# One TensorE queue, ten transposes: from runs of eight and two to single ones between 512-column matmuls

## The chip, the core and the metric

The kernel is one program on one core of a Trainium2 chip. Its time is device microseconds (us), the median of the runs shown. TensorE (PE, its weight loads PEld) multiplies, VectorE (DVE) and ScalarE (ACT) work elementwise, GpSimd (POOL) issues gathers and does a little elementwise work, SyncE (SP) issues plain transfers. Each engine takes its own instructions in the order in which they are written, and semaphores hold an engine back until another has done something.

## What is computed

A graph layer over 1250 nodes of width 512 and 20000 edges, followed by a layer of experts. The part that matters here is the work per edge:

```python
src, dst = (edge_index[0], edge_index[1])
edge_feat = jnp.concatenate([x[src], x[dst], edge_attr], axis=-1)
h = mish(edge_feat @ W1 + b1)
messages = mish(h @ W2 + b2)
agg = jax.ops.segment_sum(messages, dst, num_segments=x.shape[0])
...
```

Each row of `x` is first normalised; `mish(x)` is `x * tanh(softplus(x))`. After it come the node update, a normalisation and the experts' layer, which the change does not touch.

## The kernel before

A prologue multiplies the node table by the first two parts of `W1`, so that `x[src] @ W1a` and `x[dst] @ W1b` are rows of two tables in memory. It also orders the edges into tiles of 128. The edge loop (`edge_phase`) then handles the tiles in pairs, 83 of them, in a software pipeline that is written out in full: in step `s`, each engine does something for several pairs at once. TensorE's code gives them letters: `p = s` (first linear layer), `n = s + 1` (transposing the edge attributes of the next pair), `r = s - 1` and `g = s - 2` (second linear layer), `m = s - 4` (summing messages into nodes).

What one pair goes through:

- GpSimd gathers rows of the source table into `gath` (L698) and adds rows of the target table to them (L705). It does this two pairs ahead of TensorE's step, and waits for `gath_read`, which TensorE raises when it has read a slot.
- TensorE transposes the pair's edge attributes into PSUM (two transposes, L893, semaphore `eaT_ps`); ScalarE copies them out (L745, `eaT_hi`); VectorE computes the low-order rest of the same data (L777, `eaT_lo`).
- TensorE transposes the gathered rows into the PSUM tile `ps_1` with eight transposes (`gathered_bank`, L832), four for each of two PSUM banks, and adds the edge attributes' product to them with eight matmuls of 256 columns (L866, L867). The last of these raises `lin1_ps`.
- ScalarE takes the exponential (L729, `exp1`); VectorE adds one to it (L809); further steps give `h`, split into a high part `hTh` and a low part `hTl` (L802, L814).
- TensorE multiplies by `W2` in matmuls of 512 columns: for each half `j` of the pair a bias and eight with `hTh` (`hi_tile`), and four with `hTl` (`lo_tile`). All of these but the bias have the line of the helper `lin2`, L837.
- The messages are split likewise (L822; L797 on VectorE, L713 on GpSimd). TensorE sums them by node with four matmuls of 512 columns (L878, L879) into the other half of `ps_1`, and VectorE adds the sums to `agg` in two instructions (`add_sums`, L770, semaphore `summed`), one for each half. Each of them first loads the number of the node block into a register (L765).

Three waits of TensorE matter. The eight gathered transposes stand behind `both_gath` and `eaT_lo`. The second four of them also wait for `summed`, because an older pair's sums lie in the same bank until `add_sums(o, 1)` has read them. The `hTl` matmuls wait for `h_lo`. On VectorE, step `s` begins with L777, then `add_sums(o, 1)`; in the middle come L809, whose wait is for `exp1`, and right behind it `add_sums(m, 0)`.

Of the kernel before, what the change touches and what calls it, by code (L numbers as in the profile page):

```python
# [20 lines left out]
P = 128  # L21
# [3 lines left out]
KC = HID // P  # L25
# [584 lines left out]
def edge_phase(nc, T):  # L610
    W2h, W2l, Wch, Wcl = T["W2h"], T["W2l"], T["Wch"], T["Wcl"]
    ident, minus_r, bias_r, half_col, iota_n = T["ident"], T["minus_r"], T["bias_r"], T["half_col"], T["iota_n"]
# [3 lines left out]
    IN, GA, A2, E2 = 4, 3, 3, 2 * P  # L616

    ctx, sems = ExitStack(), []
    with ctx:
        def sb(name, shape, dt=F32):  # L620
            return ctx.enter_context(nc.sbuf_tensor(name, shape, dt))

        def sem(name):
            sems.append(nc.alloc_semaphore(name))
            return sems[-1]

        idx_sl = sb("idx_sl", [P, IN, 2, 3], I32)
        ea_sl = sb("ea_sl", [P, IN, 2, 2 * EDIM])
        eaT = sb("eaT", [2 * EDIM, 2, E2], F32R)
        gath = sb("gath", [P, GA, 2, HID])  # L630
        act1 = sb("act1", [P, 2, KC, E2])
        act2 = sb("act2", [P, A2, 2, HID])
        hTh = sb("hTh", [P, 2, KC, E2], F32R)
        hTl = sb("hTl", [P, 2, KC, E2], F32R)
# [5 lines left out]
        ps_1 = ctx.enter_context(nc.psum_tensor("ps_1", [P, 2, KC, E2], F32))  # L640
# [9 lines left out]
        S = {n: sem("e_" + n) for n in names}  # L650
# [4 lines left out]
        def exists(p):  # L655
            return 0 <= p < PAIRS

        def loaded(sem_of_slot, n, p, per_pair):
            return sem_of_slot[p % n], (p // n + 1) * per_pair

        def sums(p):
            return ps_1[:, (p + 1) % 2].rearrange("p d e -> p (d e)").rearrange("p (j n) -> p j n", j=2)
# [6 lines left out]
        @block.sync  # L669
        def _(sp):  # L670
            for s in range(FIRST, LAST + 1):
                p = s + 5
                if exists(p):
                    k = p % IN
                    if p >= IN:
                        sp.wait_ge(*loaded(both_gath, GA, p - IN, 32))
                        sp.wait_ge(S["eaT_ps"], p - IN + 1)
                        sp.wait_ge(S["dst_ready"], p - IN + 1)
                    for j in range(2):
                        first = sp.value_load(start_i[0:1, p * 2 + j:p * 2 + j + 1], min_val=0, max_val=EDGES)  # L680
                        sp.dma_start(idx_sl[:, k, j, :], idx_scr[bass.ds(first, P), :]).then_inc(idx_in[k], 16)
                        for half in range(2):
                            sp.dma_start(ea_sl[:, k, j, half * EDIM:(half + 1) * EDIM], ea_scr[bass.ds(first, P), :]).then_inc(ea_in[k], 16)
                if s == PAIRS - 3:
                    sp.wait_ge(*loaded(both_gath, GA, PAIRS - 1, 32))
                    sp.dma_start(w_raw[:], T["W3"].rearrange("(k p) n -> p k n", p=P)).then_inc(S["w3_in"], 16)
# [139 lines left out]

        @block.tensor
        def _(pe):
            def gathered_bank(p, bank):
                for d in (2 * bank, 2 * bank + 1):  # L830
                    for j in range(2):
                        ins = nc.tensor.matmul(ps_1[:, p % 2, d, j * P:(j + 1) * P], lhsT=gath[:, p % GA, j, d * P:(d + 1) * P], rhs=ident[:],  # L832
                                               is_transpose=True, start=(d == 2 * bank and j == 0), stop=False, skip_group_check=True)
                return ins

            def lin2(p, j, d, part, weights, last=False):
                return nc.tensor.matmul(ps_2[:, p % 2, j, :], part[:, p % 2, d, j * P:(j + 1) * P], weights[:, d, :], start=False, stop=last)  # L837

            def hi_tile(p, j):
                nc.tensor.matmul(ps_2[:, p % 2, j, :], minus_r[:], bias_r[:, 1, :], start=True, stop=False)  # L840
                for d in range(KC):
                    lin2(p, j, d, hTh, W2h)
                    lin2(p, j, d, hTh, W2l)

            def lo_tile(p, j):
                for d in range(KC):
                    ins = lin2(p, j, d, hTl, W2h, d == KC - 1)
                return ins

            for s in range(FIRST, LAST + 1):  # L850
                p, n, r, g, m = s, s + 1, s - 1, s - 2, s - 4
                if exists(g):
                    hi_tile(g, 0)
                if exists(p):
                    pe.wait_ge(*loaded(both_gath, GA, p, 32))
                    pe.wait_ge(S["eaT_lo"], p + 1)
                    gathered_bank(p, 0)
                    if p >= 5:
                        pe.wait_ge(S["summed"], (p - 4) * 2)
                    gathered_bank(p, 1).then_inc(S["gath_read"], 1)  # L860
                if exists(g):
                    pe.wait_ge(S["h_lo"], g + 1)
                    lo_tile(g, 0)
                if exists(p):
                    for d in range(KC):
                        nc.tensor.matmul(ps_1[:, p % 2, d, :], Wch[:, d * P:(d + 1) * P], eaT[:, p % 2, :], start=False, stop=False, skip_group_check=True)  # L866
                        ins = nc.tensor.matmul(ps_1[:, p % 2, d, :], Wcl[:, d * P:(d + 1) * P], eaT[:, p % 2, :], start=False, stop=True, skip_group_check=True)  # L867
                    ins.then_inc(S["lin1_ps"], 1)
                if exists(g):
                    lo_tile(g, 1).then_inc(S["lin2_ps"], 1)  # L870
                if exists(m):
                    pe.wait_ge(S["onehot_ready"], m + 1)
                    pe.wait_ge(S["msg_lo0_ready"], m + 1)
                    pe.wait_ge(S["msg_lo1_ready"], m + 1)
                    pe.wait_ge(S["h_ready"], min(m + 4, PAIRS))
                    o = sums(m)
                    for j in range(2):
                        nc.tensor.matmul(o[0:NE, j, :], onehot[:, m % 2, j, :], msg_hi[:, m % 2, j, :], start=True, stop=False)  # L878
                        ins = nc.tensor.matmul(o[0:NE, j, :], onehot[:, m % 2, j, :], msg_lo[:, m % 2, j, :], start=False, stop=True)  # L879
                    ins.then_inc(S["sum_ps"], 1)  # L880
                if exists(r):
                    if r >= 2:
                        pe.wait_ge(S["msg_ready"], r - 1)
                    pe.wait_ge(S["h_hi"], r + 1)
                    hi_tile(r, 1)
                if exists(n):
                    pe.wait_ge(*loaded(ea_in, IN, n, 64))
                    if n >= 2:
                        pe.wait_ge(S["h_ready"], n - 1)
                    if n >= 5:  # L890
                        pe.wait_ge(S["summed"], (n - 5) * 2 + 1)
                    for j in range(2):
                        ins = nc.tensor.transpose(ps_1[:, n % 2, 0, j * P:(j + 1) * P], ea_sl[:, n % IN, j, :], ident[:])  # L893
                    ins.then_inc(S["eaT_ps"], 1)
            pe.wait_ge(S["w3_lo"], 2 * KC)

    nc.clear_and_free_semaphores(sems)
# [875 lines left out]
```

## Time and profile before

| | |
|---|---|
| median of the runs | 1304.73 us |
| profiled execution, first to last instruction | 1304.1 us |
| of it, the edge loop (first to last exponential of the first layer) | 139.7 to 905.1 us |
| TensorE busy over the span | 86% |
| VectorE, ScalarE, GpSimd busy over the span | 76%, 67%, 56% |

The profile shows one execution of the program; its own time is the span of 1304.1 us and the 0.6 us by which the median is longer lie around it or between runs. Shares of busy time over the span mix the prologue, the edge loop, the node phase and the experts; inside the loop all of them are higher. Matmuls overlap in TensorE's pipeline, so that a matmul's recorded duration is longer than the distance to the next one; the distances between starts tell the pace.

### The profile page before, as it was taken

Reading aid. Unit: us, or ns where it says so; the run is one execution under the profiler, and the core shown is the slowest. Engines: PE = TensorE matmul, PEld = TensorE weight load, DVE = VectorE, ACT = ScalarE, POOL = GpSimd, SP = SyncE. Lnnn points to the kernel's source line nnn. Section 1 sums busy time; section 2 is a strip of 40 time slices with the busy share of each in tenths; the row PEclk is TensorE's granted clock in tenths of the full one; section 3 lists DMA queues with packets and bytes.
Section 4 is the critical chain, followed back from the end, with each engine's and each line's share of the span. In section 5 each row is a group of like instructions: output and inputs, shape, how many; then the busy total and the mean of one; then the engine's idle time right before and its main releaser. Section 6 shows DMA issues by size and latency. Waiting matters only on the chain. (4 is left out here: it accounts for less than half of the span.)

```text
span 1304.1 us, 21085 instructions
## 1 busy us (share of the span) xinstructions
PE 1121.5 (86%) x5823; PEld 912.0 (70%) x5824; DVE 986.5 (76%) x1793; ACT 875.0 (67%) x1061; POOL 734.9 (56%) x589
## 2 busy tenths in 40 slices
PE   0993699999999999999999999999479985679972
PEld 0762577888887888888888888888357764568851
DVE  2931389999999999999999999999737776643373
ACT  1310499999999999999999999999435441433340
POOL 1331677787877777777877778773211210744310
PEclk9997799999999999999999999999679995689965
DMA  5443766666666666676666666664010112634452
GB/s 149 161 164 87 154 131 127 127 127 129 126 126 127 126 130 126 128 128 128 126 129 127 130 126 126 126 123 105 16 50 26 46 48 90 193 106 115 126 188 84
DMA packets 137306, 153.49 MB, mean 118 GB/s; under 512 B 79293, under 2 KB 87884, under 8 KB 137129
## 3 DMA queue, kind: packets, MB, share of 16 engines
q0 software_dynamic: 40912, 101.69, 37.1%
q1 hardware_dynamic: 96281, 50.65, 14.8%
q8 instruction: 42, 0.69, 0.2%
q14 instruction: 55, 0.45, 0.1%
q10 hardware_dynamic: 16, 0.02, 0.0%
HBM read 141.73 MB, written 15.66 MB: 121 GB/s over the span
## 5 line engine op out<-in xcount | busy, mean ns | idle before, releaser
L698 POOL DMA_INDIRECT gath<-src_table,idx_sl x166 | 223.8, 1348 | 147.7 <-PE ps L832 86.5
L705 POOL DMA_INDIRECT gath<-dst_table,idx_sl x166 | 273.2, 1645 | 50.4 <-issue 50.4
L837 PE MATMUL ps<-W2h,hTh 128*128 128x512 f32 x664 | 263.0, 396 | 0.0
L837 PE MATMUL ps<-W2l,hTh 128*128 128x512 f32 x664 | 262.9, 396 | 0.0
L837 PE MATMUL ps<-W2h,hTl 128*128 128x512 f32 x664 | 188.5, 405 | 0.0
L713 POOL TENSOR_TENSOR msg_lo<-act,msg_hi 128x512 fp32r<-128x512 f32 x83 | 153.0, 1843 | 34.1 <-DVE msg_hi L822 34.1
L770 DVE TENSOR_TENSOR agg<-agg,ps 125x512 f32 x166 | 114.0, 687 | 58.2 <-issue 44.1
L837 PEld LDWEIGHTS ps<-W2l,hTh 128*128 128x128 f32 x664 | 125.1, 188 | 29.4
L837 PEld LDWEIGHTS ps<-W2h,hTh 128*128 128x128 f32 x664 | 125.5, 189 | 26.3
L729 ACT ACTIVATE act<-ps 128x1024 f32<-128x1024 f32 x83 | 85.2, 1027 | 72.8 <-issue 46.9
L832 PE MATMUL ps<-ident,gath 128*128 128x128 f32 x664 | 103.7, 282 | 29.0 <-DMA gath<-dst_table,idx_sl 14.9
L837 PEld LDWEIGHTS ps<-W2h,hTl 128*128 128x128 f32 x664 | 113.0, 189 | 15.5
L832 PEld LDWEIGHTS ps<-ident,gath 128*128 128x128 f32 x664 | 77.5, 142 | 58.3 <-DVE agg L770 26.6
L805 DVE SCALAR_TENSOR_TENSOR act<-act,ps 128x1024 f32<-128x1024 f32 x83 | 100.6, 1212 | 2.4 <-issue 1.3
L782 DVE SCALAR_TENSOR_TENSOR act<-act,ps 128x1024 f32<-128x1024 f32 x83 | 100.8, 1214 | 2.1 <-ACT act L748 2.1
L814 DVE TENSOR_TENSOR hTl<-act,hTh 128x1024 fp32r<-128x1024 f32 x83 | 101.0, 1217 | 0.0
L740 ACT ACTIVATE act<-act,half_col 128x1024 f32<-128x1024 f32 x83 | 95.8, 1154 | 2.7
L754 ACT ACTIVATE act<-act,half_col 128x1024 f32<-128x1024 f32 x83 | 95.6, 1152 | 2.7
L738 ACT ACTIVATE act<-act 128x1024 f32<-128x1024 f32 x83 | 88.1, 1062 | 3.8 <-DVE act L809 2.7
L757 ACT ACTIVATE act<-act 128x1024 f32<-128x1024 f32 x83 | 88.1, 1062 | 2.6
L751 ACT ACTIVATE act<-act 128x1024 f32<-128x1024 f32 x83 | 87.0, 1049 | 3.5 <-DVE act L817 3.5
L748 ACT ACTIVATE act<-act 128x1024 f32<-128x1024 f32 x83 | 87.4, 1054 | 0.0
(315 smaller groups left out, 2580.7 us busy)
## 6 DMA issues: line engine op xcount, KB each, us to landing
f_w_raw<-in_L_ffn_w_dram SPq DMA_DIRECT2D x32, 512.0 KB, 4.7
ea_sl<-ea_scr SPq DMA_DIRECT2D x332, 32.0 KB
ea_scr<-in_edge_attr_dram POOLq DMA_DIRECT2D x1, 5000.0 KB
w_raw<-in_L_gnn_W_dram SPq DMA_DIRECT2D x3, 1024.0 KB, 18.7
idx_sl<-idx_scr SPq DMA_DIRECT2D x166, 1.5 KB
gath<-src_table,idx_sl POOLq DMA_INDIRECT x166
gath<-dst_table,idx_sl POOLq DMA_INDIRECT x166
x_raw<-in_x_dram SPq DMA_DIRECT2D x5, 500.0 KB
```

Source lines behind the costliest of these rows:

```text
L698: pool.indirect_dma_start(out=gath[:, k, j, :], out_offset=None, in_=src_table[:, :], in_offset=bass.IndirectOffsetOnAxis(ap=idx_sl[:, p % ...
L705: pool.indirect_dma_start(out=gath[:, k, j, :], out_offset=None, in_=dst_table[:, :], in_offset=bass.IndirectOffsetOnAxis(ap=idx_sl[:, p % ...
L713: nc.gpsimd.tensor_tensor(msg_lo[:, p % 2, 1], act2[:, p % A2, 1], f32(msg_hi[:, p % 2, 1]), ALU.subtract).then_inc(S["msg_lo1_ready"], 1)
L738: nc.scalar.activation(a1, a1, ACT.Square).then_inc(S["sq1"], 1)
L740: nc.scalar.activation(a1, a1, ACT.Ln, bias=half_col[:], scale=0.5).then_inc(S["ln1"], 1)
L754: nc.scalar.activation(a2, a2, ACT.Ln, bias=half_col[:], scale=0.5).then_inc(S["ln2"], 1)
L770: nc.vector.tensor_tensor(row, row, sums(p)[0:NB, j, :], ALU.add).then_inc(S["summed"], 1)
L782: nc.vector.scalar_tensor_tensor(out=h, in0=h, scalar=1.0, in1=ps_1[:, r % 2], op0=ALU.subtract, op1=ALU.mult).then_inc(S["h_ready"], 1)
L805: nc.vector.scalar_tensor_tensor(out=a3, in0=a3, scalar=1.0, in1=ps_2[:, f % 2], op0=ALU.subtract, op1=ALU.mult).then_inc(S["msg_ready"], 1)
L814: nc.vector.tensor_tensor(hTl[:, r % 2], h, f32(hTh[:, r % 2]), ALU.subtract).then_inc(S["h_lo"], 1)
L832: ins = nc.tensor.matmul(ps_1[:, p % 2, d, j * P:(j + 1) * P], lhsT=gath[:, p % GA, j, d * P:(d + 1) * P], rhs=ident[:], is_transpose=True ...
L837: return nc.tensor.matmul(ps_2[:, p % 2, j, :], part[:, p % 2, d, j * P:(j + 1) * P], weights[:, d, :], start=False, stop=last)
```

## The change

Only TensorE's code in the edge loop is written in another order. No instruction is added or removed, and no semaphore. `hi_tile` and `lo_tile` are taken apart: the first four gathered transposes stand one by one behind the last four `hTh` matmuls of the tile `(g, 0)`, the other four behind its four `hTl` matmuls, and the two attribute transposes behind the last two `hTh` matmuls of the tile `(r, 1)`. The waits go with the first matmul of each such group: `both_gath` and `eaT_lo` now stand in front of four `hTh` matmuls, and `summed` beside `h_lo` in front of the first `hTl` matmul.

```diff
@@ -826,48 +826,59 @@
 
         @block.tensor
         def _(pe):
-            def gathered_bank(p, bank):
-                for d in (2 * bank, 2 * bank + 1):
-                    for j in range(2):
-                        ins = nc.tensor.matmul(ps_1[:, p % 2, d, j * P:(j + 1) * P], lhsT=gath[:, p % GA, j, d * P:(d + 1) * P], rhs=ident[:],
-                                               is_transpose=True, start=(d == 2 * bank and j == 0), stop=False, skip_group_check=True)
-                return ins
+            def gathered(p, n):
+                d, j = n // 2, n % 2
+                return nc.tensor.matmul(ps_1[:, p % 2, d, j * P:(j + 1) * P], lhsT=gath[:, p % GA, j, d * P:(d + 1) * P], rhs=ident[:],
+                                        is_transpose=True, start=(n % 4 == 0), stop=False, skip_group_check=True)
+
+            def attributes(n, j):
+                return nc.tensor.transpose(ps_1[:, n % 2, 0, j * P:(j + 1) * P], ea_sl[:, n % IN, j, :], ident[:])
 
             def lin2(p, j, d, part, weights, last=False):
                 return nc.tensor.matmul(ps_2[:, p % 2, j, :], part[:, p % 2, d, j * P:(j + 1) * P], weights[:, d, :], start=False, stop=last)
 
-            def hi_tile(p, j):
+            def bias_2(p, j):
                 nc.tensor.matmul(ps_2[:, p % 2, j, :], minus_r[:], bias_r[:, 1, :], start=True, stop=False)
-                for d in range(KC):
-                    lin2(p, j, d, hTh, W2h)
-                    lin2(p, j, d, hTh, W2l)
-
-            def lo_tile(p, j):
-                for d in range(KC):
-                    ins = lin2(p, j, d, hTl, W2h, d == KC - 1)
-                return ins
+
+            def hi_part(p, j, d):
+                lin2(p, j, d, hTh, W2h)
+                lin2(p, j, d, hTh, W2l)
 
             for s in range(FIRST, LAST + 1):
                 p, n, r, g, m = s, s + 1, s - 1, s - 2, s - 4
                 if exists(g):
-                    hi_tile(g, 0)
+                    bias_2(g, 0)
+                    hi_part(g, 0, 0)
+                    hi_part(g, 0, 1)
                 if exists(p):
                     pe.wait_ge(*loaded(both_gath, GA, p, 32))
                     pe.wait_ge(S["eaT_lo"], p + 1)
-                    gathered_bank(p, 0)
-                    if p >= 5:
-                        pe.wait_ge(S["summed"], (p - 4) * 2)
-                    gathered_bank(p, 1).then_inc(S["gath_read"], 1)
+                for q in range(4):
+                    d, weights = 2 + q // 2, (W2h, W2l)[q % 2]
+                    if exists(g):
+                        lin2(g, 0, d, hTh, weights)
+                    if exists(p):
+                        gathered(p, q)
+                if exists(p) and p >= 5:
+                    pe.wait_ge(S["summed"], (p - 4) * 2)
                 if exists(g):
                     pe.wait_ge(S["h_lo"], g + 1)
-                    lo_tile(g, 0)
+                for q in range(4):
+                    if exists(g):
+                        lin2(g, 0, q, hTl, W2h, q == KC - 1)
+                    if exists(p):
+                        ins = gathered(p, 4 + q)
+                        if q == 3:
+                            ins.then_inc(S["gath_read"], 1)
                 if exists(p):
                     for d in range(KC):
                         nc.tensor.matmul(ps_1[:, p % 2, d, :], Wch[:, d * P:(d + 1) * P], eaT[:, p % 2, :], start=False, stop=False, skip_group_check=True)
                         ins = nc.tensor.matmul(ps_1[:, p % 2, d, :], Wcl[:, d * P:(d + 1) * P], eaT[:, p % 2, :], start=False, stop=True, skip_group_check=True)
                     ins.then_inc(S["lin1_ps"], 1)
                 if exists(g):
-                    lo_tile(g, 1).then_inc(S["lin2_ps"], 1)
+                    for d in range(KC):
+                        ins = lin2(g, 1, d, hTl, W2h, d == KC - 1)
+                    ins.then_inc(S["lin2_ps"], 1)
                 if exists(m):
                     pe.wait_ge(S["onehot_ready"], m + 1)
                     pe.wait_ge(S["msg_lo0_ready"], m + 1)
@@ -882,16 +893,23 @@
                     if r >= 2:
                         pe.wait_ge(S["msg_ready"], r - 1)
                     pe.wait_ge(S["h_hi"], r + 1)
-                    hi_tile(r, 1)
+                    bias_2(r, 1)
+                    hi_part(r, 1, 0)
+                    hi_part(r, 1, 1)
+                    hi_part(r, 1, 2)
                 if exists(n):
                     pe.wait_ge(*loaded(ea_in, IN, n, 64))
                     if n >= 2:
                         pe.wait_ge(S["h_ready"], n - 1)
                     if n >= 5:
                         pe.wait_ge(S["summed"], (n - 5) * 2 + 1)
-                    for j in range(2):
-                        ins = nc.tensor.transpose(ps_1[:, n % 2, 0, j * P:(j + 1) * P], ea_sl[:, n % IN, j, :], ident[:])
-                    ins.then_inc(S["eaT_ps"], 1)
+                for j in range(2):
+                    if exists(r):
+                        lin2(r, 1, 3, hTh, (W2h, W2l)[j])
+                    if exists(n):
+                        ins = attributes(n, j)
+                        if j == 1:
+                            ins.then_inc(S["eaT_ps"], 1)
             pe.wait_ge(S["w3_lo"], 2 * KC)
 
     nc.clear_and_free_semaphores(sems)
```

The first place is TensorE's order at the gathered transposes, in the second half of a step. A name in brackets is that of an earlier phase from which the semaphore was taken over: `bias_hi_ready` is `eaT_lo`, `dve_step` one slot of `both_gath`, `x_in1` is `summed`, `xT_lo` is `h_lo`. Before:

```order
L837 MATMUL ps<-W2h,hTh 128x512
L837 MATMUL ps<-W2l,hTh 128x512
L832 MATMUL ps<-ident,gath 128x128 [waits bias_hi_ready,dve_step]
L832 MATMUL ps<-ident,gath 128x128 x3
L832 MATMUL ps<-ident,gath 128x128 [waits x_in1]
L832 MATMUL ps<-ident,gath 128x128 x3
L837 MATMUL ps<-W2h,hTl 128x512 [waits xT_lo]
L837 MATMUL ps<-W2h,hTl 128x512 x3
L866 MATMUL ps<-eaT,Wch 128x256
```

The same place of TensorE's order in the changed kernel:

```order
L838 MATMUL ps<-W2l,hTh 128x512
L838 MATMUL ps<-W2h,hTh 128x512 [waits bias_hi_ready,dve_step]
L831 MATMUL ps<-ident,gath 128x128
L838 MATMUL ps<-W2l,hTh 128x512
L831 MATMUL ps<-ident,gath 128x128
L838 MATMUL ps<-W2h,hTh 128x512
L831 MATMUL ps<-ident,gath 128x128
L838 MATMUL ps<-W2l,hTh 128x512
L831 MATMUL ps<-ident,gath 128x128
L838 MATMUL ps<-W2h,hTl 128x512 [waits xT_lo,x_in1]
L831 MATMUL ps<-ident,gath 128x128
```

The wait for `eaT_lo` stands four `hTh` matmuls earlier than it did, the wait for `summed` has those four matmuls and four transposes between itself and it, and the last transpose, which raises `gath_read`, stands right before the 256-column matmuls.

The second place is TensorE's order at the attribute transposes; `src_in` is a slot of the attributes' load, `xt_tr` is `h_ready`. Before:

```order
L837 MATMUL ps<-W2h,hTh 128x512
L837 MATMUL ps<-W2l,hTh 128x512
L893 MATMUL ps<-ident,ea_sl 128x128 [waits x_in1,xt_tr,src_in]
L893 MATMUL ps<-ident,ea_sl 128x128
L840 MATMUL ps<-bias_r,minus_r 128x512
```

The same place of TensorE's order in the changed kernel:

```order
L838 MATMUL ps<-W2l,hTh 128x512
L838 MATMUL ps<-W2h,hTh 128x512 [waits x_in1,xt_tr,src_in]
L835 MATMUL ps<-ident,ea_sl 128x128
L838 MATMUL ps<-W2l,hTh 128x512
L835 MATMUL ps<-ident,ea_sl 128x128
L841 MATMUL ps<-bias_r,minus_r 128x512
```

The same eight `hTh` matmuls and two transposes end with the same transpose, which raises `eaT_ps`; the waits stand two matmuls earlier.

## Rows read from the trace of the kernel before

**Rows 1.** Busy time by engine, mid-loop and last gather-free steps; then PEclk, DMA share, GB/s.
```profile
300.00:800.00 500.00, 492.60 (x2559) 402.41 (x2558) 461.25 (x694) 457.42 (x481) 393.70 (x267) 1.00 0.66 127
888.00:906.00 18.00, 18.00 (x97) 15.11 (x96) 17.47 (x25) 17.13 (x20) 2.60 (x2) 1.00 0.46 137
```

**Rows 2.** Waits, 300 to 800 us: us in total, times, longest.
```profile
PEld ps L832 <- DVE agg L770: 18.2, 50, 0.7
```

**Rows 3.** TensorE timeline, one step: start, duration, engine, line, operation.
```profile
505.98 0.38 PE L893 MATMUL ps<-ident,ea_sl 128*128 128x128 f32 x2
...
506.43 0.40 PE L837 MATMUL ps<-W2h,hTh 128*128 128x512 f32 x1
...
508.30 1.38 PE L832 MATMUL ps<-ident,gath 128*128 128x128 f32 x8
...
510.45 0.28 PE L866 MATMUL ps<-eaT,Wch 128*128 128x256 f32 x1
...
511.28 0.28 PE L867 MATMUL ps<-eaT,Wcl 128*128 128x256 f32 x1
```

**Rows 4.** Weight-load timeline, same step.
```profile
509.02 0.42 PEld L832 LDWEIGHTS ps<-ident,gath 128*128 128x128 f32 x4 [0.36 <-DVE agg L770]
```

**Rows 5.** VectorE timeline, one step and the start of the next.
```profile
504.20 0.69 DVE L770 TENSOR_TENSOR agg<-agg,ps 125x512 f32 x1
...
507.26 0.43 DVE L777 TENSOR_TENSOR eaT<-ps,eaT 64x256 fp32r<-64x256 f32 x1
508.28 0.69 DVE L770 TENSOR_TENSOR agg<-agg,ps 125x512 f32 x1 [0.60 <-issue]
...
512.75 0.68 DVE L809 TENSOR_SCALAR act<-act 128x1024 f32<-128x1024 f32 x1
513.57 0.69 DVE L770 TENSOR_TENSOR agg<-agg,ps 125x512 f32 x1
```

**Rows 6.** ScalarE timeline, the exponential of lin1, mid-loop.
```profile
511.60 1.03 ACT L729 ACTIVATE act<-ps 128x1024 f32<-128x1024 f32 x1 [0.64 <-issue]
```

**Rows 7.** All executions of that exponential: duration min/median/max, first and last start.
```profile
L729 ACT ACTIVATE act<-ps x83: 1006/1027/1029, 139.7 to 905.1; 128x1024 f32<-128x1024 f32 x83
```

**Rows 8.** ScalarE timeline at the loop's end.
```profile
896.03 1.02 ACT L729 ACTIVATE act<-ps 128x1024 f32<-128x1024 f32 x1 [0.29 <-PE ps L867]
...
905.07 1.03 ACT L729 ACTIVATE act<-ps 128x1024 f32<-128x1024 f32 x1 [0.29 <-PE ps L867]
```

**Rows 9.** Register loads of add_sums, all: duration ns min/median/max.
```profile
L765 DVEq TENSOR_LOAD <-block_i x166: 299/318/970, 174.9 to 937.2; - x166
```

**Rows 10.** The same loads, 888 to 906 us.
```profile
L765 DVEq TENSOR_LOAD <-block_i x4: 300/302/310, 888.1 to 900.6; - x4
```

**Rows 11.** VectorE timeline at the loop's end.
```profile
892.03 0.43 DVE L777 TENSOR_TENSOR eaT<-ps,eaT 64x256 fp32r<-64x256 f32 x1
892.50 0.69 DVE L770 TENSOR_TENSOR agg<-agg,ps 125x512 f32 x1
```

**Rows 12.** GpSimd timeline, one step.
```profile
506.36 1.69 POOL L705 DMA_INDIRECT gath<-dst_table,idx_sl  x1 [0.30 <-issue]
507.50 1.86 POOL L713 TENSOR_TENSOR msg_lo<-act,msg_hi 128x512 fp32r<-128x512 f32 x1
510.47 1.49 POOL L698 DMA_INDIRECT gath<-src_table,idx_sl  x1 [1.12 <-PE ps L832]
512.27 1.29 POOL L698 DMA_INDIRECT gath<-src_table,idx_sl  x1 [0.30 <-issue]
```

**Rows 13.** VectorE, an early step whose gathered transposes wait for eaT_lo.
```profile
144.10 0.43 DVE L777 TENSOR_TENSOR eaT<-ps,eaT 64x256 fp32r<-64x256 f32 x1 [2.57 <-ACT eaT L745]
```

**Rows 14.** Weight loads of that early step.
```profile
144.64 0.29 PEld L832 LDWEIGHTS ps<-ident,gath 128*128 128x128 f32 x2 [4.96 <-issue]
```

**Rows 15.** Weight loads of the node phase, not covered by a matmul.
```profile
986.29 0.18 PEld L1209 LDWEIGHTS ps_u<-w1h_w3h,catTh 128*126 128x126 f32 x1 [0.25 <-issue]
986.40 0.19 PEld L1210 LDWEIGHTS ps_u<-w1l_w3l,catTh 128*126 128x126 f32 x1
```

## The prediction

> **What bounds the kernel now.** I read the busy times by stretch first. In the middle of the loop TensorE is busy 98.5% of the time, VectorE and ScalarE 92%, all at a granted clock of 1.00; when the gathers are over, TensorE is busy all of the time [rows 1]. So TensorE is near its limit, but something still holds it. The waits tell what: the weight loads of the gathered transposes wait 18.2 us in 500 for `add_sums` of VectorE, some 0.36 us in nearly every step [rows 2]. The reader should then follow one step through the timelines, to see that a loop over three engines sets the step and not TensorE's work alone:
>
> - `add_sums(m, 0)` starts at 504.20; VectorE works on to L777, which ends at 507.26 + 0.43 = 507.69, and the step's other addition, `add_sums(o, 1)`, ends at 508.28 + 0.69 = 508.97 [rows 5]: 4.77 us.
> - TensorE resumes with a weight load at 509.02 [rows 4], does four transposes and four `hTl` matmuls, starts the 256-column matmuls at 510.45 and ends the last of them at 511.28 + 0.28 = 511.56 [rows 3]: 2.59 us.
> - ScalarE's exponential runs from 511.60 to 512.63 [rows 6]: 1.07 us.
> - VectorE starts L809 at 512.75 and the next `add_sums(m, 0)` at 513.57 [rows 5]: 0.94 us. That instruction needs a register, which is loaded only behind L809's wait for the exponential.
>
> Together 9.37 us, with no link that has more than about 0.1 us to spare. The loop has 83 exponentials from 139.7 to 905.1 us [rows 7], 9.33 us a step on the mean.
>
> One part of it is not work. The addition at 508.28 came 0.60 us after L777 had ended [rows 5]. Its register load is long: such loads take 0.30 to 0.97 us [rows 9], and 0.30 us when GpSimd has nothing more to gather [rows 10], where the addition follows L777's end by 0.04 us [rows 11]. In the loop a gather's issue (L705) lies beside this load [rows 12]. Without it, the last steps take 905.07 - 896.03 = 9.04 us [rows 8], and that is TensorE's own work.
>
> **The change, part by part.**
>
> *A transpose's price.* Eight 512-column matmuls go from 506.43 to 508.30, 0.234 us each; two transposes and one such matmul take 506.43 - 505.98 = 0.45 us, so a transpose costs 0.108 us, in a run of two and where a matmul follows it [rows 3]. From the restart at 509.02 to 510.45 four transposes and four matmuls take 1.43 us; less 4 x 0.234 that leaves 0.49 us, so at most 0.12 us for a transpose, restart included [rows 3, 4]. What a transpose costs alone between two long matmuls the trace doesn't show. From below, the eight 256-column matmuls are (511.28 - 510.45) / 7 = 0.118 us apart [rows 3], so 128 columns could pass in 0.059 us, if the weight loads on both sides were covered. But the next matmul's load can't be covered by so short an instruction: exposed, it takes 986.40 - 986.29 = 0.11 us [rows 15]. From above, that exposed load behind a stream of 0.059 us, one after the other, makes 0.17 us. I take 0.108 us, since both neighbourhoods that a lone transpose has, a matmul ahead and a matmul behind, are already in the rows of the run of two.
>
> The Trainium skill ("TensorE: Matmul & The Clock Gate", section Back-to-back issue gap) gives 56 ns for an isolated 128-column matmul at the full clock; the row shows 0.108 us for these transposes. By the page's figure the loop below would be shorter by 8 x 0.052 = 0.42 us a step, an estimate.
>
> *The wait for `summed`* stays in front of the same work: it was followed by four transposes, four `hTl` matmuls and the 256-column matmuls, and still is. It gets later only by TensorE's coming later, and stops being last.
>
> *The wait for `eaT_lo`* now stands four 512-column matmuls earlier, 0.94 us. Until now it stood ahead of the transposes at 508.30, and L777 had ended at 507.69 [rows 3, 5], so it cost nothing. In the new order the third pair of `hTh` matmuls stands behind it. That one started four matmuls before the transposes, at 508.30 - 0.94 = 507.36, before L777's end. Queued behind the wait are the last four `hTh` matmuls, all the transposes, the `hTl` matmuls and the 256-column ones, for which ScalarE's exponential waits. So a new loop closes, which leaves out `add_sums(o, 1)` and takes in four more matmuls and four more transposes:
>
> - from L777's end to TensorE's weight load 0.11 us, as in the early step where the transposes waited for the same semaphore (144.10 + 0.43 to 144.64) [rows 13, 14]; the load itself, now exposed, 0.11 us [rows 15]: 0.22;
> - eight 512-column matmuls and eight transposes, 8 x (0.234 + 0.108) = 2.73;
> - 256-column matmuls to the end of the last, 511.56 - 510.45 = 1.11 [rows 3];
> - exponential with its start, 1.07, and from it to `add_sums(m, 0)`, 0.94 [rows 5, 6];
> - from there to L777's end, 507.69 - 504.20 = 3.49 [rows 5].
>
> Sum: 9.56 us, against 9.37 now. TensorE then stands still some 0.5 us a step (9.56 less 9.04), in front of the third pair of `hTh` matmuls rather than between the transposes.
>
> *Attribute transposes.* Their last one still comes after the same eight matmuls and one transpose; the waits move up by two matmuls, on `h_ready` and a load that are due long before. I cost it at nothing: `eaT_hi` would have to be 0.4 us later to hold L777, which follows other work of VectorE.
>
> *GpSimd's queue.* `gath_read` comes with the last transpose, which stood four `hTl` matmuls before the 256-column matmuls and now stands right before them: 4 x 0.234 = 0.94 us later in the step. GpSimd waits for it 1.12 us already [rows 12] and takes about 9.05 us for the rest (from 0.79 us before 510.47 to L713's end one step after 507.50 + 1.86), less than a step. The gathers are for a pair that TensorE reads nearly a step after the issue has ended, so 0.94 us is covered. L713's part of the messages is ready at 509.36, and the sums come four matmuls after 511.28, past 512.2 [rows 3, 12]. What does change is the company of VectorE's register loads: the first load meets an earlier phase of the gathers and should shrink to 0.30 us. That helps the old loop, not the new one, which doesn't contain it.
>
> So the likeliest time: 0.19 us x 75 full steps = 14 us; the last three steps, 9.04 us now, rise to 9.56 as well, 1.6 us. Against the profiled 1304.1 us that is 1319.9, and with the 0.6 us between it and the median **1320 us**. Bounds: if the exposed load or the semaphore costs nothing extra, 9.45 us and 1312 us; if the lone transpose costs 0.118, 9.64 us and 1327 us; at 0.17 us, 10.06 us and 1359 us, a rival.
>
> **The rivals.**
>
> *The lone transpose is cheaper.* With 0.059 us, the new loop is 9.56 - 8 x 0.049 = 9.17 us; TensorE's own work falls to 8.55. Then the steps win 0.20 us x 75, the last three lose 0.13: about 1290 us. With the Trainium skill's 56 ns (the page and section above) it would be an estimated 9.14 us and 1288 us. For it: the load of a transpose's weights would be covered by the long matmul ahead. Against it: the matmul behind needs its own 0.11 us [rows 15], and the run of two shows no cheaper transpose.
>
> *The register load of `add_sums(m, 0)` is slowed.* GpSimd's issues shift against VectorE's loads, and the load inside the new loop may come to lie where the other lies now. It then takes 0.97 instead of 0.32 us [rows 9], the step 10.2 us, and 0.84 x 75 + 1.6 puts the time at 1369 us. It decides from about 0.14 us of lengthening on, where the time is 2% up. Against it: the load starts with the exponential's end, 512.63, and lies beside a source gather's issue at 512.27 now without being long, as the 0.94 us to `add_sums(m, 0)` contain it [rows 6, 12]; after the shift it should lie at the end of the first source gather's issue (510.47 + 0.94 to 512.90).
>
> *A lone transpose costs a full load more,* 0.17 us: 10.06 us, 1359 us. It needs the load to wait for the transpose's stream; the run of two speaks against it.
>
> *The early wait isn't last.* If `eaT_lo` came half a microsecond sooner, the step would fall to TensorE's 9.04 us: 1280 us. But L777 stands behind VectorE's other work, in order, and that starts from the exponential.
>
> **How the numbers follow.** Forecast as worked out, 0.80, mostly 1312 to 1328 us; cheaper transpose 0.05; slowed register load 0.08; dearer transpose 0.03; early wait hidden 0.04. The range 1303 to 1334 takes in the bounds of the forecast and a partly hidden wait, and leaves the rest out. A measurement can tell about 2% from no change, 26 us here: 1278.6 to 1330.8. Slower than that are the two slow rivals and the upper edge of the forecast, 0.16 together; faster next to nothing, 0.02; within it 0.82.
>
> **What would show it.** In the changed profile, TensorE's idle time should stand in front of the third `hTh` pair of a step, put down to L777; the wait for `add_sums` at the transposes should be gone; start to start, a long matmul and a transpose should take 0.34 us; exponentials should be 9.5 to 9.6 us apart, to the loop's end; the first `add_sums` of a step should follow L777 closely. I am wrong if the pair takes 0.29 or 0.40 us, if the second register load is long, or if TensorE reaches the wait after L777's end.

## The result and the profile after

The changed kernel takes 1339.1 us against 1304.7 us in the same runs, a ratio of 1.0266 with a 95% interval of 1.0252 to 1.0280: slower, by more than twice the 15 us that I forecast, and outside the range. The profiled execution spans 1337.8 us. All of the loss lies in the edge loop, whose exponentials now go from 139.1 to 937.9 us, 798.8 us against 765.4 [rows 7]; that is 33.4 of 33.7 us. This is the view of all executions of that exponential in the changed kernel:

```profile
L729 ACT ACTIVATE act<-ps x83: 1024/1028/1033, 139.1 to 937.9; 128x1024 f32<-128x1024 f32 x83
```

Busy time in the middle of the loop, columns as in [rows 1]:

```profile
300.00:800.00 500.00, 473.65 (x2458) 374.15 (x2457) 496.19 (x666) 437.68 (x460) 395.75 (x256) 1.00 0.63 122
```

TensorE fell from 98.5% to 94.7%, and VectorE rose from 92% to 99%, although the change gave it nothing to do: 9.70 us of each step of 9.77. The clock is 1.00 as before. Of the waits of the same stretch, this one is new:

```profile
PE ps L838 <- DVE eaT L777: 26.3, 51, 0.9
```

TensorE's wait for `add_sums` at the transposes [rows 2] is gone, and a wait of the third `hTh` pair for L777 (`eaT_lo`) has taken its place, as forecast. One step of TensorE shows it, with the pace of the lone transposes:

```profile
512.99 0.47 PE L838 MATMUL ps<-W2h,hTh 128*128 128x512 f32 x1 [0.51 <-DVE eaT L777]
513.30 0.27 PE L831 MATMUL ps<-ident,gath 128*128 128x128 f32 x1
...
513.64 0.27 PE L831 MATMUL ps<-ident,gath 128*128 128x128 f32 x1
...
513.99 0.27 PE L831 MATMUL ps<-ident,gath 128*128 128x128 f32 x1
```

The gap of 0.51 us stands in front of the third pair. Transposes follow each other at 513.30, 513.64 and 513.99, so a long matmul and a transpose take 0.345 us, 0.342 by the sum. So far the new loop is the one worked out. But the step takes 9.77 us, not 9.56: the exponentials start at 507.18 and 516.96. The missing 0.21 us is on VectorE, in the part of the loop from `add_sums(m, 0)` to L777:

```profile
509.16 0.69 DVE L770 TENSOR_TENSOR agg<-agg,ps 125x512 f32 x1
...
511.50 0.89 DVE L822 CAST msg_hi<-act 128x1024 fp32r<-128x1024 f32 x1
512.42 0.43 DVE L777 TENSOR_TENSOR eaT<-ps,eaT 64x256 fp32r<-64x256 f32 x1
...
514.61 1.08 DVE L786 TENSOR_TENSOR dloc<-idx_sl,block_off 128x2 f32<-128x2 int32 x1
```

From 509.16 to L777's end at 512.85 it is 3.69 us; it was 3.49 [rows 5]. The cast of the messages, L822, takes 0.89 us, and 0.69 in nearly all steps before. Further on, the tiny subtraction for `dloc` takes 1.08 us; it was 0.15. It does not lie in the loop, but with both of them VectorE's own row is full, and would by itself set about the same step. Run 1 below tells the two apart. What stood beside them on GpSimd:

```profile
507.00 1.31 POOL L698 DMA_INDIRECT gath<-src_table,idx_sl  x1 [1.11 <-PE ps L831]
...
510.33 2.14 POOL L705 DMA_INDIRECT gath<-dst_table,idx_sl  x1 [0.30 <-issue]
...
513.78 1.88 POOL L713 TENSOR_TENSOR msg_lo<-act,msg_hi 128x512 fp32r<-128x512 f32 x1
```

The cast lies inside the issue of a target gather, which itself takes 2.14 us; the one beside the cast took 1.69 before [rows 12]. The subtraction ends at 515.69, just behind GpSimd's part of `msg_lo`, 515.66. GpSimd's whole row comes 0.95 us later in the step, with `gath_read`: its first issue starts 0.18 us ahead of the exponential now and 1.13 us before [rows 6, 12]. I had looked only at what that does to GpSimd and to the register loads.

### The profile page after: what moved, and what is told of

Same layout as the page of the kernel before. It is cut to its first block and busy times, and to the rows that moved or that the text cites. A ratio compares the mean times of both kernels' runs of the same rounds, so it can differ in the third digit from the quotient of the medians.

```text
span 1337.8 us, 21163 instructions
## 1 busy us (share of the span) xinstructions
PE 1122.6 (84%) x5823; PEld 891.1 (67%) x5824; DVE 1067.9 (80%) x1793; ACT 873.2 (65%) x1061; POOL 764.4 (57%) x589
## 5 line engine op out<-in xcount | busy, mean ns | idle before, releaser
L705 POOL DMA_INDIRECT gath<-dst_table,idx_sl x166 | 304.6, 1835 | 50.5 <-issue 50.5
L838 PE MATMUL ps<-W2h,hTh 128*128 128x512 f32 x664 | 275.6, 415 | 41.9 <-DVE eaT L777 41.9
L838 PE MATMUL ps<-W2l,hTh 128*128 128x512 f32 x664 | 282.3, 425 | 0.0
L838 PE MATMUL ps<-W2h,hTl 128*128 128x512 f32 x664 | 214.6, 435 | 0.0
L831 PE MATMUL ps<-ident,gath 128*128 128x128 f32 x664 | 179.5, 275 | 19.5 <-DMA gath<-dst_table,idx_sl 14.6
L838 PEld LDWEIGHTS ps<-W2h,hTl 128*128 128x128 f32 x664 | 119.0, 188 | 30.8
L831 PEld LDWEIGHTS ps<-ident,gath 128*128 128x128 f32 x664 | 93.6, 142 | 20.1 <-DMA gath<-dst_table,idx_sl 15.0
L805 DVE SCALAR_TENSOR_TENSOR act<-act,ps 128x1024 f32<-128x1024 f32 x83 | 100.2, 1207 | 2.0 <-ACT act L757 2.0
L786 DVE TENSOR_TENSOR dloc<-idx_sl,block_off 128x2 f32<-128x2 int32 x83 | 84.0, 1012 | 18.9 <-DMA idx_sl<-idx_scr 18.9
L738 ACT ACTIVATE act<-act 128x1024 f32<-128x1024 f32 x83 | 88.1, 1062 | 8.9 <-DVE act L809 1.8
L875 PE MATMUL ps<-eaT,Wch 128*128 128x256 f32 x332 | 90.4, 304 | 0.0
L757 ACT ACTIVATE act<-act 128x1024 f32<-128x1024 f32 x83 | 88.0, 1060 | 2.6
```

What stands on the lines that cost most here:

```text
L705: pool.indirect_dma_start(out=gath[:, k, j, :], out_offset=None, in_=dst_table[:, :], in_offset=bass.IndirectOffsetOnAxis(ap=idx_sl[:, p % ...
L805: nc.vector.scalar_tensor_tensor(out=a3, in0=a3, scalar=1.0, in1=ps_2[:, f % 2], op0=ALU.subtract, op1=ALU.mult).then_inc(S["msg_ready"], 1)
L831: return nc.tensor.matmul(ps_1[:, p % 2, d, j * P:(j + 1) * P], lhsT=gath[:, p % GA, j, d * P:(d + 1) * P], rhs=ident[:], is_transpose=Tru ...
```

## Experiments

Theory A: the early wait closes the loop of 9.56 us, and 0.2 us more come from VectorE's instructions waiting for GpSimd's, which have moved. Rival B: TensorE's new order costs all of it. Rivals C and D: a lone transpose costs less, or more, than one in a run.

**1. The early wait alone.** Transposes stay in runs, and only two waits move:

```diff
                 if exists(g):
-                    hi_tile(g, 0)
-                if exists(p):
+                    nc.tensor.matmul(ps_2[:, g % 2, 0, :], minus_r[:], bias_r[:, 1, :], start=True, stop=False)
+                    for d in range(KC):
+                        if d == 2 and exists(p):
+                            pe.wait_ge(*loaded(both_gath, GA, p, 32))
+                            pe.wait_ge(S["eaT_lo"], p + 1)
+                        lin2(g, 0, d, hTh, W2h)
+                        lin2(g, 0, d, hTh, W2l)
...
```

> The kernel before, with its transposes in runs of eight and two, but the waits for both_gath and eaT_lo four long matmuls earlier, in front of the third hTh pair; gath_read comes as early as before against lin1. Theory A (the early wait costs 0.19 us a step as worked out, and the other 0.21 us that the changed kernel lost are VectorE's cast of the messages, L822 there, waiting for a gather's issue that has moved): 9.56 us a step, about 1320 us, the cast at 0.69 us. Rival B (the early wait itself costs all of it): 9.77 us a step, 1339 us.

1332.2 us, ratio 1.0215 (1.0196 to 1.0233): between the two. Neither number came true, and the trace says why. The cast's duration changes from step to step, in VectorE's timeline:

```profile
508.54 0.89 DVE L822 CAST msg_hi<-act 128x1024 fp32r<-128x1024 f32 x1
...
511.65 0.15 DVE L786 TENSOR_TENSOR dloc<-idx_sl,block_off 128x2 f32<-128x2 int32 x1
...
518.32 0.69 DVE L822 CAST msg_hi<-act 128x1024 fp32r<-128x1024 f32 x1
```

Between 300 and 800 us, 23 steps have the short cast and take 9.57 us, and 29 have the long one and take 9.77 (medians). The subtraction is short in all of them, the register load inside the loop takes at most 0.32 us, and VectorE stands idle for 0.26 us or more even in the long steps. So the loop through the early wait takes 9.77 us with the long cast alone: neither a full row on VectorE nor that register load is needed for it. A was wrong in that GpSimd's phase would stay. The cast starts 0.14 to 0.57 us into a target gather's issue in the short steps and 0.64 to 1.00 in the long ones.

**2. `gath_read` late, nothing else.**

```diff
-                    gathered_bank(p, 1).then_inc(S["gath_read"], 1)
+                    ins = gathered_bank(p, 1)
                 if exists(g):
                     pe.wait_ge(S["h_lo"], g + 1)
-                    lo_tile(g, 0)
+                    ins = lo_tile(g, 0)
+                if exists(p):
+                    ins.then_inc(S["gath_read"], 1)
```

> The kernel before, only gath_read is raised by the last hTl matmul of the tile (g, 0) instead of the last gathered transpose, 0.94 us later, so that GpSimd's work shifts as in the changed kernel. Theory A: the cast lengthens from 0.69 to 0.89 us and the subtraction for dloc from 0.15 to about 1.1 us, the first register load shrinks to 0.30 us; VectorE's own row of work is then 9.6 to 9.7 us, so 1320 to 1335 us, if the phases stay as in the changed kernel. Rival B (nothing is lost to GpSimd's shift): only the register load shrinks, 9.04 us a step, 1280 us.

1311.7 us, ratio 1.0058 (1.0042 to 1.0075), less than A's least. The cast stays at 0.68 us in 45 of the 53 steps in the middle of the loop, but the subtraction for `dloc` is long in nearly all, and again ends just behind GpSimd's `msg_lo`, which runs from 511.46 for 1.88 us:

```profile
512.29 1.08 DVE L786 TENSOR_TENSOR dloc<-idx_sl,block_off 128x2 f32<-128x2 int32 x1
```

VectorE is then busy without a gap (496.1 of 500 us) and sets a step of 9.5 us. So a later GpSimd alone slows the kernel, against B, but through the subtraction and VectorE's full row, and not through the cast in the loop.

**3. Four lone transposes, no early wait.** The last four gathered transposes stand behind the four `hTl` matmuls one by one, which makes `gath_read` late as well:

```diff
-                    gathered_bank(p, 1).then_inc(S["gath_read"], 1)
                 if exists(g):
                     pe.wait_ge(S["h_lo"], g + 1)
-                    lo_tile(g, 0)
+                for q in range(KC):
+                    if exists(g):
+                        lin2(g, 0, q, hTl, W2h, q == KC - 1)
+                    if exists(p):
+                        d, j = 2 + q // 2, q % 2
+                        ins = nc.tensor.matmul(ps_1[:, p % 2, d, j * P:(j + 1) * P], lhsT=gath[:, p % GA, j, d * P:(d + 1) * P], rhs=ident[:],
...
+                            ins.then_inc(S["gath_read"], 1)
```

> The kernel before, only the last four gathered transposes stand one by one behind the four hTl matmuls; no wait moves ahead of a matmul that it did not hold before, but gath_read is as late as in the changed kernel. Theory A: as the run with a late gath_read, within 0.5%, since a lone transpose costs what one in a run costs (0.34 us for a pair of long matmul and transpose). Rival C (lone transposes are dearer): longer than that run by over 0.5%.

1314.2 us, ratio 1.0075 (1.0058 to 1.0092), 0.2% above the run before it: as A has it. But VectorE sets the step here too (busy 496.3 of 500 us), so that the run says little of a lone transpose's price.

**4 and 5. Both kernels without the target gather.** The second gather is left out, and the first raises `both_gath`. The output lacks the target rows' term.

```diff
-                                                in_offset=bass.IndirectOffsetOnAxis(ap=idx_sl[:, p % IN, j, 0:1], axis=0)).then_inc(src_gath[k], 16)
...
-                        pool.indirect_dma_start(out=gath[:, k, j, :], out_offset=None, in_=dst_table[:, :],
...
-                                                compute_op=ALU.add).then_inc(both_gath[k], 16)
+                                                in_offset=bass.IndirectOffsetOnAxis(ap=idx_sl[:, p % IN, j, 0:1], axis=0)).then_inc(both_gath[k], 16)
```

> The changed kernel without the gather that adds the target rows, so GpSimd issues half as many gathers; the output lacks the target term. Theory A: the cast is back at 0.69 us, the loop through the early wait remains: 9.56 us a step, about 1322 us. Rival B (TensorE's new order costs all): 9.77 us a step, 1339 us.

> The kernel before without the gather that adds the target rows (the output lacks the target term); beside the changed kernel without it, whose steps took 9.57 us. Theory A (the early wait closes a loop of 9.56 us, and GpSimd's gathers add to VectorE's work beside it): 9.04 us a step here, TensorE's own work, about 1270 us. Rival B (the early wait is cheap, and the changed kernel's steps are long for TensorE's order itself): 9.4 us or more a step.

1311.7 and 1266.3 us. Both loops start some 10 us earlier, so the steps are compared. The exponentials of the changed kernel without that gather (the line is 8 less):

```profile
L721 ACT ACTIVATE act<-ps x83: 1023/1027/1028, 129.4 to 912.0; 128x1024 f32<-128x1024 f32 x83
```

That is 782.6 us for 82 steps, 9.57 us in mid-loop, with the cast at 0.69: theory A's loop. The kernel before takes 9.03 us a step, with TensorE busy all the time, in the view by stretch:

```profile
300.00:800.00 500.00, 500.00 (x2656) 418.92 (x2655) 489.00 (x720) 478.04 (x500) 195.76 (x165) 1.00 0.30 75
```

**6. `hTl` ahead of the waits.** In the kernel before, `lo_tile(g, 0)` and its wait move in front of those for `both_gath` and `eaT_lo`.

```diff
                     hi_tile(g, 0)
+                    pe.wait_ge(S["h_lo"], g + 1)
+                    lo_tile(g, 0)
                 if exists(p):
                     pe.wait_ge(*loaded(both_gath, GA, p, 32))
...
-                if exists(g):
-                    pe.wait_ge(S["h_lo"], g + 1)
-                    lo_tile(g, 0)
```

> The kernel before with the four hTl matmuls of the tile (g, 0) moved ahead of the waits for both_gath and eaT_lo, transposes in runs. Between the waits and the 256-column matmuls only the transposes remain, so theory A has no loop through lin1 above 8.6 us; left are TensorE's 9.04 us and VectorE's own row. gath_read comes late against lin1, as in the run with a late gath_read, so the subtraction for dloc should be long (1.07 us) and VectorE set the step at 9.5 us: 1312 us. If GpSimd's phase spares it, 9.04 to 9.1 us: 1280 to 1285 us. Rival B: no dearer than 9.1 us, whatever VectorE shows.

1313.9 us, ratio 1.0062 (1.0042 to 1.0082): a shorter loop and no gain, since VectorE, with the subtraction at 1.07 us, takes 9.5 us.

**7. The changed kernel with `msg_lo` between the gathers.** All work and TensorE's order are kept; one piece of GpSimd's code moves up:

```diff
+                p = s - 4
...
+                    nc.gpsimd.tensor_tensor(msg_lo[:, p % 2, 1], act2[:, p % A2, 1], f32(msg_hi[:, p % 2, 1]), ALU.subtract).then_inc(S["msg_lo1_ready"], 1)
...
                 p = s + 1
                 if exists(p):
                     k = p % GA
                     pool.wait_ge(*loaded(src_gath, GA, p, 32))
...
-                p = s - 4
...
```

> The changed kernel with one thing moved on GpSimd: its part of msg_lo stands between the source gathers and the target gathers rather than behind both. All work is kept, and TensorE's order. Theory A: the cast of the messages meets no target gather and the subtraction for dloc no msg_lo, so both are short (0.69 and 0.15 us) and the step is the loop's 9.57 us, about 1322 us. Rival B: 9.77 us, 1339 us.

1324.5 us, ratio 1.0154 (1.0135 to 1.0173). Cast and subtraction, in VectorE's timeline:

```profile
506.83 0.69 DVE L822 CAST msg_hi<-act 128x1024 fp32r<-128x1024 f32 x1
...
509.74 0.15 DVE L786 TENSOR_TENSOR dloc<-idx_sl,block_off 128x2 f32<-128x2 int32 x1
```

and the step is 9.57 us. `msg_lo` waits for the cast and starts 0.08 us behind it, so that the target gathers now come after the cast. This is the test that settles it: GpSimd's order alone gives back 14.6 of the 34.4 us, and what remains is the early wait, as run 11 shows.

**8 and 9. The same move with the shorter loop, and on the kernel before.**

> The hTl matmuls of the tile (g, 0) ahead of the waits, as in the run before this one but one, and msg_lo between the gathers on GpSimd. Theory A: neither the loop nor VectorE's lengthened instructions are left, so TensorE's own work sets the step: 9.04 to 9.1 us, 1278 to 1285 us, below both kernels. Rival B: as without the move on GpSimd.

> The kernel before, TensorE's order untouched, with GpSimd's part of msg_lo between the source and the target gathers. Theory A: the loop through summed loses the long register load (0.95 to 0.30 us), so TensorE's own work sets the step: 9.04 us, about 1279 us, and the changed kernel's counterpart with the same move (9.57 us a step) shows the early wait alone. If the load stays long on some steps: up to 1300 us.

1278.7 us (0.9801, 0.9783 to 0.9818) and 1277.2 us (0.9801, 0.9783 to 0.9820), both faster than either kernel. In the second, by stretch:

```profile
300.00:800.00 500.00, 500.00 (x2653) 418.44 (x2652) 484.39 (x719) 473.44 (x499) 409.23 (x278) 1.00 0.67 132
```

TensorE never stands still, at 9.03 us a step, and no register load in the middle of the loop is longer than 0.32 us. The cast takes 0.83 us there, beside source gathers now, and that costs nothing, since TensorE sets the step. So the 2% that could be had lay in GpSimd's order; moving `hTl` adds nothing.

**10. Lone transposes where TensorE sets the pace.** Run 8, with the last four transposes behind the `hTl` matmuls of the tile `(g, 1)`, which so come ahead of the 256-column ones.

```diff
-                    gathered_bank(p, 1).then_inc(S["gath_read"], 1)
+                for q in range(KC):
+                    if exists(g):
+                        ins = lin2(g, 1, q, hTl, W2h, q == KC - 1)
...
+                    if exists(p):
+                        d, j = 2 + q // 2, q % 2
+                        ins = nc.tensor.matmul(ps_1[:, p % 2, d, j * P:(j + 1) * P], lhsT=gath[:, p % GA, j, d * P:(d + 1) * P], rhs=ident[:],
...
-                if exists(g):
-                    lo_tile(g, 1).then_inc(S["lin2_ps"], 1)
```

> The kernel with hTl matmuls of the tile (g, 0) ahead of the waits and msg_lo between the gathers (1278.7 us, TensorE's own work), now with four of the gathered transposes one by one behind the hTl matmuls of the tile (g, 1), so that lone transposes stand where TensorE's work alone sets the step. Theory A: a lone transpose costs what one in a run costs, so 9.03 us a step and 1279 us, within 0.3%. Rival C (the load is covered, a lone transpose costs 0.06 us): 4 x 0.05 us less a step, 1263 us. Rival D (it costs a full load more): 4 x 0.06 us more, 1298 us.

1300.4 us, ratio 0.9966 (0.9950 to 0.9981): by the number within 0.2% of D's 1298 us, but not for D's reason. The lone transposes keep their pace:

```profile
506.92 0.27 PE L869 MATMUL ps<-ident,gath 128*128 128x128 f32 x1
...
507.26 0.27 PE L869 MATMUL ps<-ident,gath 128*128 128x128 f32 x1
...
507.61 0.27 PE L869 MATMUL ps<-ident,gath 128*128 128x128 f32 x1
```

0.345 us a pair. The step is 9.29 us on the mean because a new wait came in. The bias of the tile `(r, 1)` stands four matmuls behind the 256-column ones now, and eight before, and waits for VectorE's L805:

```profile
PEld ps L840 <- DVE act L805: 22.9, 53, 0.7
```

0.21 of the 0.24 us by which the steps are longer than run 8's stand at that bias, between the matmul ahead of it and the one behind; TensorE's other distances hardly differ. So the time says nothing of the transposes. The next run but one does.

**11. The early wait alone, without GpSimd's interference** (run 1 with `msg_lo` between the gathers).

> The kernel with the early wait alone (transposes in runs; 9.57 and 9.77 us a step in turn), with msg_lo between the gathers. Theory A: the cast is short in all steps, and the step is the loop's 9.57 us, about 1322 us, as the changed kernel with the same move on GpSimd (1324.5 us). Rival B (the early wait alone costs more than the loop): 9.63 us or more on the mean.

1322.7 us, ratio 1.0141 (1.0125 to 1.0158), 9.57 us a step, with transposes in runs; run 7 has the same step with lone ones. Against run 9, which differs by the early wait alone, that is 45.4 us, or 0.54 us a step: what the early wait costs where nothing else holds the loop. In the kernel before, the long register load already held the step at 9.37 us, so that only 0.20 us of it showed.

**12. Only the attribute transposes alone** (run 9 with this part of the change).

```diff
-                    hi_tile(r, 1)
+                    nc.tensor.matmul(ps_2[:, r % 2, 1, :], minus_r[:], bias_r[:, 1, :], start=True, stop=False)
+                    for d in range(KC - 1):
+                        lin2(r, 1, d, hTh, W2h)
+                        lin2(r, 1, d, hTh, W2l)
...
+                for j in range(2):
+                    if exists(r):
+                        lin2(r, 1, KC - 1, hTh, (W2h, W2l)[j])
...
```

> The kernel before with msg_lo between the gathers (1277.2 us, 9.03 us a step, TensorE's own work), and the two attribute transposes alone behind the last two hTh matmuls of the tile (r, 1), which is the one part of the change that puts no more work behind a wait that is late. Theory A: a lone transpose costs what one in a run costs: 9.03 to 9.05 us a step, 1277 to 1280 us. Rival C (the weight load is covered, 0.06 us each): 2 x 0.05 us less, 1269 us. Rival D (a full load more): 2 x 0.06 us more, 1287 us.

1279.2 us, ratio 0.9803 (0.9785 to 0.9820), 9.02 to 9.03 us a step: within 0.2% of run 9, with TensorE busy all the time, by stretch:

```profile
300.00:800.00 500.00, 500.00 (x2655) 417.03 (x2655) 484.66 (x719) 473.59 (x499) 409.32 (x278) 1.00 0.68 132
```

Rivals C and D, 1269 and 1287 us, are out.

## Why the prediction was wrong

- *A transpose's price*, 0.108 us: 0.345 - 0.234 = 0.11 us alone. Right. The cheaper and the dearer transpose are refuted by run 12, and by runs 7 and 11, where the step is the same with eight lone transposes and with runs; runs 3 and 10 don't bear on it, since VectorE or another wait sets their step.
- *The wait for `eaT_lo`*: right in place and, by itself, in size. Where GpSimd doesn't interfere, the step is 9.57 us (runs 4, 7, 11) against 9.56 worked out. That it fits to 0.01 us with lone transposes is in part luck: from L777's end to the 256-column matmuls it is 2.89 us in run 7 where I had 2.95, and over these, the first of which now follows a transpose, 1.19 where I had 1.11. Run 7's loop goes from 140.4 to 925.0 us, 19.2 us more than before; I had 15.6, with nothing for the first four steps, which lengthen by 1.3 us together, and a cast of up to 0.84 us still stands in ten steps.
- *The wait for `summed`* and *the attribute transposes*: right; the first is no longer waited for, the second cost nothing (run 12).
- *GpSimd's queue* is the step that failed. I wrote that 0.94 us of delay were covered and that "what does change is the company of VectorE's register loads". The loads did shrink to 0.30 us. But VectorE's own instructions changed company as well, and I carried the link from `add_sums(m, 0)` to L777's end over as 3.49 us. It measured 3.69 us, through the cast; times some 75 steps that is 15 us, and the 14.6 us of run 7 agree. That GpSimd's shift would also fill VectorE's row, by the subtraction, was in none of my terms either; run 2 shows what it costs where the loop is shorter, a step of 9.5 us. The mechanism was that of my second rival, an instruction lengthened by GpSimd's shift, but with another victim: that rival named the register load inside the loop, 0.65 us longer, and that load stayed at 0.30.
- The trace of before had a hint that I didn't read. The durations of all these casts and subtractions in the kernel before (ns: minimum, median, maximum):

```profile
L822 DVE CAST msg_hi<-act x83: 678/687/889, 168.7 to 931.5; 128x1024 fp32r<-128x1024 f32 x83
...
L786 DVE TENSOR_TENSOR dloc<-idx_sl,block_off x83: 151/153/1082, 119.3 to 885.4; 128x2 f32<-128x2 int32 x83
```

Two of the 83 casts take 0.89 us, which became the rule. They start at 628.32 and 787.73, inside target gathers' issues that start at 627.00 and 786.41 and take 2.28 and 2.30 us. The subtractions behind these two casts are the ones that take 1.08 us. So the very overlap, and its price, stood in the trace of before.

## What to carry to other kernels

When a change moves the time at which one engine releases another, follow that engine's whole row through the step and look at which instructions it will then lie beside, not only at its own slack; minimum and maximum of an instruction's duration in the trace before show whether it can be lengthened. A wait that moves ahead of other work closes a loop through all of that work, and its length can be added up from rows, here to some hundredths of a us, as long as no instruction in it changes its duration. Where three engines are all over 90% busy, the order on a fourth that is less busy, here GpSimd with 79% [rows 1], can be worth more than the order on the busiest.

## What the runs showed of the hardware

A transpose of 128 columns cost 0.11 us alone or in a run. VectorE's cast of 1024 columns took 0.69 us when it started 0.18 us into the issue of a target gather (506.54 and 506.36 before) and 0.89 us when it started 1.17 us into one (511.50 and 510.33). In all fourteen traces, 1162 casts, there is no exception: the 456 that started 0.64 to 1.66 us into a gather's issue took 0.88 to 0.90 us beside a target gather and 0.82 to 0.84 beside a source gather; those that started 0.14 to 0.57 us into one, 1.82 us or more into one, or beside none took 0.68 to 0.69. A subtraction of two columns with both inputs in SBUF took 1.08 instead of 0.15 us beside GpSimd's subtraction and ended when that did: all 311 that started beside it ended 0.02 to 0.03 us behind it. The Trainium skill ("SBUF — State Buffer", section Who interferes with whom) says that VectorE and GpSimd share a pair of ports, that a VectorE cast in a two-port mode contends for it, as does an instruction with two SBUF inputs against a GpSimd instruction that reads SBUF, and that whichever starts first blocks the other for the whole instruction. The subtraction agrees, 515.69 against 515.66 us. The cast agrees in part: it was held for some 0.2 us and never for the whole of a gather's issue, and not at all near the start of one. Why a part of the issue blocks and another doesn't, these runs leave open, as they do the cause of the long register loads (some 0.95 us for the second load of nearly every step before, 0.32 at most in mid-loop in run 9).
